# Three diagonal 32x32 tiles in place of one 96x96 block in the delta rule's products

## The diff under test

The stationary operands become 32 columns wide: `spread` writes each 16x16 block twice over, times the constant `pm`, which keeps a block in the left 16 columns for even heads and in the right 16 for odd ones. Each group's product is then three matmuls on 32 rows and 32 columns of the array, at the diagonal positions, two heads each. The moving operand of the scan is 32 columns (two groups), that of the blocks 48. `blocks` on ScalarE has two activations in place of six. The PE loops of `delta_blocks` and `delta_scan` are unrolled.

```diff
-def spread(eng, k, out, src, g0, g1):
-
-    n = g1 - g0
-    return eng.tensor_tensor(out[:, g0:g1, :].rearrange("p g (h i) -> p g h i", h=HPH),
-                             bcast(src, 2, HPH),
-                             bcast(k["bd"][:].rearrange("p (h i) -> p h i", h=HPH), 1, n), ALU.mult)
+def spread(eng, k, out, src):
+    return eng.tensor_tensor(out[:].rearrange("p g (h i) -> p g h i", h=2), bcast(src, 2, 2),
+                             bcast(k["pm"][:].rearrange("p (h i) -> p h i", h=2), 1, G), ALU.mult)
...
 delta_blocks
-        bKd = [p.sb(f"bKd{x}", [HC, G, HC]) for x in range(2)]
-        kq = [p.sb(f"kq{x}", [HC, G + 1, 3 * CH]) for x in range(2)]
+        bKd = [p.sb(f"bKd{x}", [HC, G, 2 * CH]) for x in range(2)]
+        kq = [p.sb(f"kq{x}", [HC, G, 3 * CH]) for x in range(2)]
...
-                    at = (g % H8) * 3 * CH
-                    last = pe.matmul(pK[x][:, g // H8, at:at + HC], bKd[x][:, g, :], flat[x][:, g * 3 * CH:g * 3 * CH + HC],
-                                     start=True, stop=True)
+                    for h in range(HPH // 2):
+                        at, rows = (g % H8) * 3 * CH, slice(32 * h, 32 * h + 32)
+                        last = pe.matmul(pK[x][rows, g // H8, at:at + 3 * CH], bKd[x][rows, g, :], kq[x][rows, g, :],
+                                         start=True, stop=True)
...
-            steps(pe, NCH, step)
+            for n in range(NCH):
+                step(n, n % 2)
...
 delta_scan
-    GW = HG + HPH - 1
+    GW = HG + 1
...
-        bdK, bdT, bdN = ([p.sb(f"{y}d{x}", [HC, G, HC]) for x in range(2)] for y in ("K", "T", "nbK"))
+        bdK, bdT, bdN = ([p.sb(f"{y}d{x}", [HC, G, 2 * CH]) for x in range(2)] for y in ("K", "T", "nbK"))
...
-                for h in range(HPH):
-                    last = nc.scalar.activation(bdN[x][:, :, h * CH:(h + 1) * CH], chunk("nbK", n), ACT.Copy,
-                                                scale=k["bd"][:, h * CH:h * CH + 1])
+                for q in range(2):
+                    last = nc.scalar.activation(bdN[x][:, :, q * CH:(q + 1) * CH], chunk("nbK", n), ACT.Copy, scale=k["par"][:, q:q + 1])
...
                 for g in range(HG):
-                    last = pe.matmul(out[:, g:g + HPH, :].rearrange("p g i -> p (g i)"),
-                                     blocks[:, a * HG + g, :], wide(tile, a, g), start=True, stop=True)
+                    for h in range(PAIRS):
+                        rows = slice(32 * h, 32 * h + 32)
+                        last = pe.matmul(out[rows, g:g + 2, :].rearrange("p g i -> p (g i)"), blocks[rows, a * HG + g, :],
+                                         tile[rows, a, g:g + 2, :].rearrange("p g i -> p (g i)"), start=True, stop=True)
...
-            later_steps(pe, NCH, step)
+            for n in range(NCH):
+                step(n, n % 2)
...
+        "pm": np.tile(np.kron(np.eye(2, dtype=np.float32), np.ones((HD, HD), np.float32)), (HPH // 2, 1)),
```

More of the change, by code:

```diff
@@ L182, in _ @@
             steps(sp, B, load)
-            for name in ("bd", "bp", "par", "stack", "nincl", "eye16", "wo"):
+            for name in ("pm", "bp", "par", "stack", "nincl", "eye16", "wo"):
                 sp.dma_start(k[name][:], io[name]).then_inc(s_const, 16)
@@ L402, in delta_blocks @@
         p = Pool(nc, ctx, "db")
-        bKd = [p.sb(f"bKd{x}", [HC, G, HC]) for x in range(2)]
-        kq = [p.sb(f"kq{x}", [HC, G + 1, 3 * CH]) for x in range(2)]
-        flat = [x[:].rearrange("p g i -> p (g i)") for x in kq]
+        bKd = [p.sb(f"bKd{x}", [HC, G, 2 * CH]) for x in range(2)]
+        kq = [p.sb(f"kq{x}", [HC, G, 3 * CH]) for x in range(2)]
         pK = [p.ps(f"pK{x}", [HC, 2, 512]) for x in range(2)]
@@ L412, in grouped, with keys @@
             return buf[:, ds(n, 1), :, :].rearrange("p n (a g) i -> p (n a) g i", a=2)
-        def keys(n, g0, g1):
-            return d["bK"][:, ds(n, 1), g0:g1, :].rearrange("p n g i -> p (n g) i")
+        def keys(n):
+            return d["bK"][:, ds(n, 1), :, :].rearrange("p n g i -> p (n g) i")
         @block.sync
@@ L429, in step @@
                 since(v, s_mm, n - 1)
-                spread(v, k, bKd[x], keys(n, 0, G), 0, G).then_inc(s_vd, 1)
+                spread(v, k, bKd[x], keys(n)).then_inc(s_vd, 1)
                 if not (isinstance(n, int) and n == 0):
@@ L435, in _ @@
                 v.tensor_copy(kq[x][:, 0:G, 2 * CH:3 * CH], bcast(k["stack"][:], 1, G)).then_inc(s_st, 1)
-                v.memset(kq[x][:, G:G + 1, :], 0.0).then_inc(s_st, 1)
             steps(v, NCH, step)
@@ L463, in step @@
                 for g in range(G):
-                    at = (g % H8) * 3 * CH
-                    last = pe.matmul(pK[x][:, g // H8, at:at + HC], bKd[x][:, g, :], flat[x][:, g * 3 * CH:g * 3 * CH + HC],
-                                     start=True, stop=True)
+                    for h in range(HPH // 2):
+                        at, rows = (g % H8) * 3 * CH, slice(32 * h, 32 * h + 32)
+                        last = pe.matmul(pK[x][rows, g // H8, at:at + 3 * CH], bKd[x][rows, g, :], kq[x][rows, g, :],
+                                         start=True, stop=True)
                 last.then_inc(s_mm, 1)
-            pe.wait_ge(s_st, 4)
-            steps(pe, NCH, step)
+            pe.wait_ge(s_st, 2)
+            for n in range(NCH):
+                step(n, n % 2)
 def delta_solve(nc, io, k, d):
@@ L569, in keys @@
                 since(v, s_r, 2 * n - 2)
-                spread(v, k, bdK[x], chunk("K", n), 0, G).then_inc(s_k, 1)
+                spread(v, k, bdK[x], chunk("K", n)).then_inc(s_k, 1)
             def solved(n, x):
                 since(v, s_u, 2 * n - 2)
-                spread(v, k, bdT[x], chunk("T", n), 0, G).then_inc(s_t, 1)
+                spread(v, k, bdT[x], chunk("T", n)).then_inc(s_t, 1)
             def step(n, x):
@@ L643, in _ @@
             result(NCH - 1, (NCH - 1) % 2)
-        def wide(tile, a, g):
-            return tile[:, a, g:g + HPH, :].rearrange("p g i -> p (g i)")
         @block.tensor
@@ L1973, in program @@
         p = Pool(nc, ctx, "all")
-        k = {"X": p.sb("X", [P, NT, C]), "ident": p.sb("ident", [P, P]), "bd": p.sb("bd", [HC, HC]),
+        k = {"X": p.sb("X", [P, NT, C]), "ident": p.sb("ident", [P, P]), "pm": p.sb("pm", [HC, 2 * CH]),
              "bp": p.sb("bp", [HC, HC // 2]), "par": p.sb("par", [HC, 2]), "stack": p.sb("stack", [HC, HD]), "nincl": p.sb("nincl", [HC, CH]),
@@ L2057, in layouts @@
         "ident": np.eye(P, dtype=np.float32),
-        "bd": np.kron(np.eye(HPH, dtype=np.float32), np.ones((HD, HD), np.float32)),
+        "pm": np.tile(np.kron(np.eye(2, dtype=np.float32), np.ones((HD, HD), np.float32)), (HPH // 2, 1)),
         "stack": np.tile(eye, (HPH, 1)),
```

## The program it belongs to

```python
q = l2norm(heads(silu(t @ Wq)))
k = l2norm(heads(silu(t @ Wk)))
v = heads(silu(t @ Wv))
beta = sigmoid(t @ Wb).transpose(0, 2, 1)
# delta_rule_chunked, one chunk of 16 tokens, every image and head:
def step(S, inp):
    qi, ki, vi, bi = inp
    kk = einsum('bhid,bhjd->bhij', ki, ki)
    T = eye + where(strict, bi[..., :, None] * kk, 0.0)
    rhs = bi[..., None] * (vi - einsum('bhcd,bhde->bhce', ki, S))
    U = solve_triangular(T, rhs, lower=True)
    qk = einsum('bhid,bhjd->bhij', qi, ki)
    O = einsum('bhcd,bhde->bhce', qi, S) + einsum('bhij,bhje->bhie', where(incl, qk, 0.0), U)
    return S + einsum('bhcd,bhce->bhde', ki, U), O
_, O = scan(step, S0, (qc, kc, vc, bc))
x = x + t + O @ Wo
```

## Baseline

| what | us |
|---|---|
| time, median of 3 runs | 1371.89 (1371.36 to 1372.28) |
| profiled execution, its own time | 1377.39 |
| its span | 1375.7 |
| `delta_blocks`: first product to last mask | 109.74 to 160.2 |
| `delta_solve`: up to its last transposes | to 208.7 |
| `delta_scan`: first product to last output product | 212.20 to 363.6 |
| PE, PEld, DVE, ACT busy in 235 to 365 (130 us) | 127.4, 124.7, 83.8, 66.9 |

### Its profile

The page is one execution under the profiler, slowest core; times in us unless marked ns, Lnnn a source line. Parts: engine busy times, 40 slices in busy tenths (PEclk is TensorE's granted clock), DMA queues, the critical chain, the costliest instruction groups (busy, mean ns, idle before and its releaser), DMA issues. The chain is left out here.

```text
span 1375.7 us, 23710 instructions
## 1 busy us (share of the span) xinstructions
PE 1094.3 (80%) x8554; PEld 878.6 (64%) x8555; DVE 635.5 (46%) x1363; ACT 404.8 (29%) x717; POOL 120.6 (9%) x162
## 2 busy tenths in 40 slices
PE   7848718999860299999967999999935189999997
PEld 5638718999750177777743777777734167777775
DVE  5646686666442022222214444444358743454443
ACT  3433315555210011111102222222221044554553
POOL 0000000000015300000014111100003100000000
PEclk9979858999955599999986999999975589999999
DMA  2011000000097101111101000000001000000000
GB/s 60 29 17 22 8 0 2 2 0 0 3 284 207 53 29 34 34 34 34 34 24 38 14 14 12 11 0 0 0 13 72 16 1 1 7 7 6 6 13 12
DMA packets 52120, 39.63 MB, mean 29 GB/s; under 512 B 30977, under 2 KB 47105, under 8 KB 51745
## 3 DMA queue, kind: packets, MB, share of 16 engines
q1 hardware_dynamic: 47074, 28.68, 8.0%
q0 software_dynamic: 4992, 10.23, 2.3%
HBM read 24.73 MB, written 12.58 MB: 27 GB/s over the span
## 5 line engine op out<-in xcount | busy, mean ns | idle before, releaser
L979 PE MATMUL et_pH<-ffn_wf,et_xT 96*128 x320 | 118.8, 516 | 3.8 <-DVE et_xT L1019 0.6
L1692 PE MATMUL mx_pF<-mx_yC,all_w 97*128 97x256 f32 x384 | 100.7, 412 | 1.4 <-ACT mx_yC L1606 0.8
L1175 PE MATMUL dc_pK<-conv_wd,dc_tC 96*128 96x432 f32 x256 | 97.8, 542 | 0.0
L1197 PE MATMUL dc_pY<-dc_yk,dc_sm 128*128 128x192 f32 x576 | 95.7, 327 | 0.7 <-ACT dc_sm L1136 0.7
L1197 PEld LDWEIGHTS dc_pY<-dc_yk,dc_sm 128*128 128x128 f32 x576 | 93.4, 190 | 3.8 <-issue 3.8
L1907 DVE TENSOR_REDUCE mx_nmz<-mx_pS 128x8 f32<-128x2048 f32 x24 | 55.0, 2293 | 83.6 <-PE mx_pS L1737 83.5
L957 ACT ACTIVATE et_hid<-et_pH 128x768 f32<-128x768 f32 x40 | 32.4, 811 | 201.9 <-PE et_pH L979 201.9
L1692 PEld LDWEIGHTS mx_pF<-mx_yC,all_w 97*128 97x128 f32 x384 | 75.3, 204 | 24.5 <-issue 8.7
L979 PEld LDWEIGHTS et_pH<-ffn_wf,et_xT 96*128 96x128 f32 x320 | 59.7, 197 | 46.9 <-issue 16.6
L996 PEld LDWEIGHTS et_pO<-ffn_wp,et_hT 128*128 128x128 f32 x480 | 80.3, 190 | 12.0 <-issue 2.0
L1027 DVE COPY et_ys<-et_pO 128x192 f32<-128x192 f32 x40 | 14.3, 358 | 159.1 <-PE et_pO L996 159.1
(11 more groups left out here) (275 smaller groups left out, 2000.2 us busy)
## 6 DMA issues: line engine op xcount, KB each, us to landing
ffn_wf<-in_wf SPq DMA_DIRECT2D x8, 576.0 KB
ffn_wp<-in_wp SPq DMA_DIRECT2D x8, 576.0 KB
tokens_by_expert<-re_zero SPq DMA_DIRECT2D x1, 3840.0 KB, 14.4
et_xs<-tokens_by_expert SPq DMA_DIRECT2D x40, 96.0 KB, 1.8
outputs_by_expert<-et_ys POOLq DMA_DIRECT2D x40, 96.0 KB, 1.9
dp_xs<-in_x SPq DMA_DIRECT2D x8, 192.0 KB
delta_V<-delta_Vt SPq DMA_DIRECT2D x96, 16.0 KB
out<-mx_yo SPq DMA_DIRECT2D x8, 192.0 KB, 2.1
```

The costliest lines, as they stand in the source:

```text
L979: last = pe.matmul(pH[:, a, 0:HW], xT[x][:, h, :], f["wf"][:, h, ds(e, 1), a * HW:(a + 1) * HW].rearrange("p e c -> p (e c)"), start=h == ...
L1175: last = pe.matmul(pK[q % 2][:, 0:QK], tC[:, h, t * P:(t + 1) * P], wd[:, h, q * QK:(q + 1) * QK], start=h == 0, stop=h == 1)
L1197: last = pe.matmul(y3[:, t, :], sm[:, q, t * P:(t + 1) * P], yk[:, q % 2, (q // 2) * C:(q // 2 + 1) * C], start=q == 0, stop=q == NK - 1)
L1692: last = pe.matmul(bank[:, a, :], w1[:, h, col + a * P:col + (a + 1) * P], yC[x][:, h, :], start=h == 0, stop=h == 1)
```

## Measured

The kernel now needs 0.79% more time.

The changed kernel takes 1381.05 us (median of 9 runs, 1376.11 to 1384.95) against 1371.36 us (9 runs of the kernel before beside them): a ratio of 1.0079, 95% interval 1.0061 to 1.0098. It is slower by some 10 us, where about 75 us less were forecast. One of the nine runs of before took 1474.50 us, far above the others, and the ratio leaves it out. The profiled execution of after has a span of 1380.0 us.

What follows compares the result with a forecast made beforehand. TensorE was taken to set the scan's 9.2 us a chunk, and after the change one chunk's dependency chain, 5.0. Savings of 67 us (scan), 13 (blocks) and 2 (scan start) gave about 80, 1292 us; predicted 1297, range 1276 to 1335.

Steps and rivals of the forecast that it cites:

- The tiles overlap, a group costs about 84 ns instead of 175: Scan products: three diagonal tiles run side by side, six passes a group, a 16-group product falling from 2.8 to about 1.35 us.
- TensorE's work in a chunk falls from 9.2 to 4.9 us, and the chunk to 5.0: Scan: the chain of one chunk, with VectorE's spread and paired products, then sets about 5.0 us; sixteen chunks save 67 us.
- the rate of 14 ns a pass: Scan's output products: 64 passes on 32 columns in 0.89 us, four tiles side by side; the same expected of diagonal tiles.
- A slower stream of many small unrolled instructions: Together with new waits, may keep some of the saving: likeliest case 1297 us instead of 1292.
- The clock is low only at the start: Scan: a clock still low at the start takes a few us off the saving of 16 x 4.2 = 67 us.
- The blocks end against the DMA issue, 13 us saved: Blocks: 2.95 to about 1.6 us a chunk would save over 20 us, but SyncE issues DMAs until 146.2.
- VectorE's spread falls from 1.75 to 0.6 us: Scan, VectorE: a spread falls from 1.75 us to a third, about 0.6.
- The strongest way to slower: Diagonal tiles don't overlap, or small instructions are supplied too slowly: kernel near 1410 us; chance of slower 0.05.

## Looking back

### Why the prediction was wrong

**The main cause of the measured outcome is the supply of instructions to TensorE.** The change cuts each 96x96 product into three, and with the loops unrolled every chunk of the scan needs 704 new instructions (352 passes, each a weight load and a matmul), where the kernel before executes 320, in a loop that fetched nothing from 260 us on (0 GB/s). The new ones come in blocks of 256 for every 3.7 to 3.8 us, and that makes some 10.4 us a chunk, where the kernel before took 9.2. What shows it: with the loops alone rolled up (and a small extra product ahead of each half) the instruction traffic in the loop fell to nothing, the gaps went, the pace rose from 34.7 to 42.8 passes in a us at the same granted clock of 0.50, and the kernel took 1364.7 us. Tiles of 96 rows and 32 columns took 1380.1 us unrolled and 1342.0 us rolled, and within the rolled kernel's trace the pace went from 33.9 to 60.1 passes in a us when the fetching ended and the clock rose. The kernel before with unrolled loops took 1371.7 us, no different from before: 320 instructions a chunk fit in. The changed kernel ran 3389 passes in 100 us of the scan, the unrolled tiles of 96 rows 3366, and the same with a moving operand of 96 columns 3455, at twice the granted clock; this last one counts for less, as its own work makes some 8.9 of its 10.2 us a chunk.

The supply is the limit that binds, but not the whole of the 75 us. Behind it stands the low clock: without the supply's gaps a chunk still took 8.5 us at 0.50, or an estimated 7.3 without the extra products, where 5.0 were forecast. That is why taking the supply's limit away gave back only 16 us (1381.05 to 1364.73). Why the clock stayed low is not shown.

The Trainium skill, page "Runtime: NRT & Kernel Launch", section "Instruction fetch mechanics", calls the cost of a block boundary mostly hidden and says that kernels prefer full unrolling, as a taken branch can stall the fetch. Here the measurement decides otherwise: the unrolled scan has 46 us of TensorE idle with no releaser but issue, and rolling the loop took the gaps away. That section's buffer for TensorE, 2,048 instructions, agrees with the rolled body of 1,456, which ran with no instruction traffic (0 GB/s in 260 to 340 us).

Point by point:

- *The tiles overlap, a group costs about 84 ns instead of 175.* Right in kind: at a clock near 1.0 a whole product on 96x32 tiles took 1.21 us, 76 ns a group. The changed kernel's 32x32 tiles ran only at clock 0.50 and took 18 ns a pass, 53 for three and 106 a group: less than 175, but more than the 84. The page "TensorEngine Tiling (Array Packing)" of the Trainium skill, section "Key Properties", has tiles load and multiply in parallel, and these rows agree.
- *TensorE's work in a chunk falls from 9.2 to 4.9 us, and the chunk to 5.0.* This is the step that failed: a chunk took some 10.4 us. The forecast took the rate of 14 ns a pass from a burst of 64 output passes and let it stand for a steady stream of 352 a chunk. A burst of that length says nothing of the supply: with the loops of the kernel before unrolled, where every instruction has to be fetched, the 64 passes still took 0.82 us (262.02 to 262.84), presumably from what had come in during the slow products before them. The steady stream got 29 to 30 ns a pass. "A slower stream of many small unrolled instructions" was named and given 5 us, together with new waits; with the low clock behind it, it made the scan 13.4 us longer instead of 67 shorter, 80 us against the forecast. (The four rows from which the 9.2 was read add up to 9.6 us, as each overlaps the next by 0.1 to 0.2; the starts of the rows do give 9.2, and nothing hangs on it.)
- *The clock is low only at the start.* Wrong as well, and the second term. It stayed at 0.50 through blocks and scan. It hides behind the supply in the changed kernel, but it limits what rolling alone brings: a chunk took 8.5 us with rolled 32x32 tiles at 0.50 (1.2 us of it the extra small products), and 5.9 us with rolled 96-row tiles mostly at full clock, though VectorE's spreads were 2 us longer there.
- *The blocks end against the DMA issue, 13 us saved.* The cap at 146.2 us never came into play. The last mask ended at 154.3 us instead of 160.2. Supply and clock ask nearly the same there: with rolled loops and no gap the window 110 to 150 us still had 1354 passes at clock 0.50, against 1333 in the changed kernel.
- *VectorE's spread falls from 1.75 to 0.6 us.* It took 0.68 to 0.69. Nothing came of it, since VectorE wasn't the limit in the changed kernel: it was busy for 40 of 100 us in the scan.
- *The strongest way to slower.* The forecast named the right cause among its ways to slower, instructions supplied too slowly, with 0.05 for slower at all, but gave it the time of another one, tiles that don't overlap, 1410 us; 1381.05 was measured.

What stays open: rolled 32x32 tiles at the full clock were not seen in any run, so the 5.0 us a chunk of the forecast is neither shown nor refuted; and why tiles of 32 rows stay at the low level is not settled: filling the gaps did not raise the clock, nor did a stream of 96 columns on top of that. Nor do 96 rows settle it, as the rolled 96x32 tiles ran at 0.50 in the blocks (TensorE busy for 36.32 of 40 us) and at 0.95 in the scan's loop. Both rolled kernels with 32-row tiles also had the small extra products; 32-row tiles without gaps and without these products were not run.

### What to carry to other kernels

Count the instructions of a stage and divide by its time before cutting matmuls into tiles. A finer tiling multiplies the instructions while the array work shrinks, and an unrolled stream got one pass (weight load and matmul) per 29 to 30 ns here, at either level of the clock; a burst of a few dozen passes tells nothing of that rate. A rolled loop body of 1,456 instructions took the limit away. Look at the granted clock of the new form as well: a stage that wins array time on small tiles may run all of it at half the clock.

### What the runs showed of the hardware that was not expected

- With the changed kernel's loops rolled TensorE ran at clock 0.50 with no idle time for 80 us on end (260 to 340 us, 3420 passes of mostly 32x32 tiles), and again when its moving operand had 96 columns (20.00 of 20 us busy, clock 0.50). The Trainium skill, page "TensorE: Matmul & The Clock Gate", Part 1, has the busy engine at 2.4 GHz; with these tiles it was busy and stayed at 1.2 GHz, while rolled 96x32 tiles reached 0.95 on average with TensorE busy for 47.45 of 60 us in the scan's loop. The same 96x32 tiles stayed at 0.50 in the blocks, busy for 36.32 of 40 us.
- The stage behind the scan slowed down too: the output projection, whose code is the same, took 9.8 us from first to last matmul start behind the changed scan (373.5 to 383.3), 7.7 behind the old one (364.7 to 372.4), with single matmuls of up to 681 ns in place of 425. Its first part ran at 0.50 (373 to 377 us), where the old one had 1.00. A low clock in the scan is not needed for that: behind the unrolled 96x32 tiles with 96 moving columns, whose scan ran at 1.00, it took 9.8 us as well (376.5 to 386.3), with the clock at 0.63 in 376 to 380.
- At clock 0.50 a pass on three 32x32 tiles took 18 ns with 32 moving columns, 26 with 48 (3.59 us for 127 of them in the blocks) and 51 with 96. If the three tiles run side by side, that is two array cycles per moving column (64, 95 and 185), and nothing is left for the load of 32 weight columns, which is hidden.
